# Splitting of routed weights: one chunk per attention block and three per shared-expert block

### What is the reference?

```python
h = tok(x)                       # 3-level wavelet, gated
h = h + attn(layernorm(h))       # FFT attention: unit spectra, bind, cumsum, unbind
h = h + ffn(layernorm(h))        # 8 routed experts (top 2) and one shared expert
h = h + mix(layernorm(h))        # RWKV time mix and channel mix
h = h + ternary(layernorm(h))

def attn(x):
    query, keys, values = (unit_projection(x @ W.T + b) for W, b in qkv)
    s = cumsum(ifft(fft(keys) * fft(values)).real, axis=1)
    return ifft(fft(s) * conj(fft(query))).real

def ffn(xt):
    scores = softmax(xt @ gate_w.T)
    _, idx = top_k(scores + gate_b, 2)
    routed = sum(comb[e] * (swiglu((xt @ w1[e] + b1[e]) * (xt @ w3[e] + b3[e])) @ w2[e] + b2[e]) for e in range(8))
    return routed + swiglu((xt @ sw1 + sb1) * (xt @ sw3 + sb3)) @ sw2 + sb2
```

### What was edited?

Beside attention one chunk in each block is split (8 in all, ring of 2 buffers in place of 4); beside the shared expert three in each block (24 in all, ring of 3 in place of 2), after tiles 1, 2 and 3. The wait for the slot list and its load stay with chunk 10, which is now in block 3 of the shared stage and was in block 5.

```diff
-        split = WeightSplit(nc, ctx, sem, a, scratch, "_a", 0, E * NJ // 2, 4)
+        split = WeightSplit(nc, ctx, sem, a, scratch, "_a", 0, NB, 2)
...
-                for k in range(3):
-                    split.load(sp, k)
+                split.load(sp, 0)
                 for k in range(split.count):
-                    if k + 3 < split.count:
-                        split.load(sp, k + 3)
+                    if k + 1 < split.count:
+                        split.load(sp, k + 1)
                     split.store(sp, k)
...
-                    for c in range(2):
-                        split.high(act, 2 * parity + c, 16 * (i - parity))
+                    split.high(act, parity, 16 * (i - parity))
...
-                    for c in range(2):
-                        split.low(dve, 2 * parity + c, 2 * i + c)
+                    split.low(dve, parity, i)
...
-        split = WeightSplit(nc, ctx, sem, a, scratch, "_s", E * NJ // 2, E * NJ // 2, 2)
+        split = WeightSplit(nc, ctx, sem, a, scratch, "_s", NB, E * NJ - NB, 3)
...
-                split.load(sp, 0)
-                split.load(sp, 1)
+                for k in range(3):
+                    split.load(sp, k)
                 for k in range(split.count):
                     split.store(sp, k)
-                    if k + 2 < split.count:
-                        split.load(sp, k + 2)
-                    if k % 2 == 0 and k >= 2:
-                        store_rows(k // 2 - 1)
+                    if k + 3 < split.count:
+                        split.load(sp, k + 3)
+                    if k % 3 == 0 and k >= 3:
+                        store_rows(k // 3 - 1)
                     if k == 10:
...
                         act_tile(act, u, s, i, j, bias, first, second)
-                        if j % 2:
-                            split.high(act, j // 2, 32 * i)
+                        if j:
+                            split.high(act, j - 1, 32 * i)
...
                         dve_tile(dve, u, s, i, j, bias, first)
-                        if j % 2:
-                            split.low(dve, j // 2, 2 * i + j // 2)
+                        if j:
+                            split.low(dve, j - 1, 3 * i + j - 1)
                         if j == LAG - 1 and not first:
                             results(i - 1)
```

### What did one profiled run look like?

One profiled execution on the slowest core, in us unless ns is written; L12 is line 12 of the kernel. 1 busy time (PEld: TensorE's weight loads), 2 busy tenths in 40 slices (PEclk: granted clock), 3 DMA queues, 4 the chain that ended last, 5 costly groups with the idle time before them and its releaser, 6 DMA issues. The chain is left out here.

```text
span 1984.7 us, 29840 instructions
## 1 busy us (share of the span) xinstructions
PE 1601.3 (81%) x9792; PEld 1354.2 (68%) x9792; DVE 1494.4 (75%) x2955; ACT 1019.5 (51%) x1686; POOL 378.9 (19%) x299
## 2 busy tenths in 40 slices
PE   1056775558999789999999999759996488986998
PEld 1023443457888679999999999724553377875887
DVE  8958999666877757777777776659998377775776
ACT  0039887223444335444444444448885445453876
POOL 0110000006700014334333343200000143240000
PEclk9567887559999989999999999979998699997999
DMA  6244343414665483526543254230000100000001
GB/s 184 71 175 143 124 144 121 145 54 94 132 202 151 144 351 69 152 48 195 147 140 88 57 161 152 31 90 0 0 0 0 48 1 0 0 0 1 13 31 43
DMA packets 104274, 183.63 MB, mean 93 GB/s; under 512 B 27409, under 2 KB 82449, under 8 KB 99553
## 3 DMA queue, kind: packets, MB, share of 16 engines
q1 hardware_dynamic: 87136, 161.69, 24.8%
q0 software_dynamic: 17024, 20.53, 6.1%
HBM read 269.41 MB, written 70.14 MB: 171 GB/s over the span
## 5 line engine op out<-in xcount | busy, mean ns | idle before, releaser
L110 PE MATMUL p_r<-xs_hi,w_r 128*128 128x256 f32 x1248 | 355.2, 285 | 1.4 <-DVE xs_lo L1878 1.4
L112 PE MATMUL p_r<-xs_hi,w_r 128*128 128x256 f32 x1248 | 351.7, 282 | 0.0
L111 PE MATMUL p_r<-xs_lo,w_r 128*128 128x256 f32 x1248 | 351.7, 282 | 0.0
L110 PEld LDWEIGHTS p_r<-xs_hi,w_r 128*128 128x128 f32 x1248 | 235.6, 189 | 1.8 <-DVE xs_lo L1878 1.8
L111 PEld LDWEIGHTS p_r<-xs_lo,w_r 128*128 128x128 f32 x1248 | 235.7, 189 | 0.0
L112 PEld LDWEIGHTS p_r<-xs_hi,w_r 128*128 128x128 f32 x1248 | 235.6, 189 | 0.0
L1850 ACT ACTIVATE lin_r<-p_r,b 128x256 f32<-128x256 f32 x312 | 130.2, 468 | 147.1 <-issue 127.1
L1752 POOL DMA_INDIRECT h_acc<-y_out,slot_token x78 | 127.0, 1628 | 357.8 <-ACT y_out L1838 304.4
L2062 PE MATMUL p_j<-xa,wm_f 128*128 128x512 f32 (+1 forms) x384 | 168.8, 597 | 1.8 <-ACT gate L2152 1.8
L1905 DVE SCALAR_TENSOR_TENSOR g_r<-p_r,b,lin_r 128x256 f32<-128x256 f32 x156 | 68.3, 479 | 89.2 <-ACT lin_r L1850 89.1
L2062 PEld LDWEIGHTS p_j<-xa,wm_f 128*128 128x128 f32 x384 | 72.8, 191 | 89.6 <-issue 89.3
(11 more groups left out here) (394 smaller groups left out, 4704.7 us busy)
## 6 DMA issues: line engine op xcount, KB each, us to landing
w_r<-w_split SPq DMA_DIRECT2D x78, 2048.0 KB
w_r<-w_split SPq DMA_DIRECT2D x39, 1024.0 KB
w_split<-chunk_a SPq DMA_DIRECT2D x16, 1024.0 KB, 5.3
w_split<-chunk_s SPq DMA_DIRECT2D x16, 1024.0 KB, 4.1
chunk_a<-in_w SPq DMA_DIRECT2D x16, 512.0 KB, 3.7
chunk_s<-in_w SPq DMA_DIRECT2D x16, 512.0 KB
b<-in_b_out SPq DMA_DIRECT2D x39, 128.0 KB, 2.0
h<-in_x SPq DMA_DIRECT2D x4, 1024.0 KB, 8.0
```

The source lines that it names most:

```text
L110: pe.matmul(out, w_hi, m_hi, start=(first and k == 0), stop=False)
L111: pe.matmul(out, w_hi, m_lo, start=False, stop=False)
L112: mm = pe.matmul(out, w_lo, m_hi, start=False, stop=(last and k == n - 1))
```

### How long did it take before?

| | before |
|---|---|
| median of the timed runs | 1991.56 us |
| the profiled execution | 1986.48 us, span 1984.7 us |
| TensorE busy | 1601.3 us, 81% |
| VectorE busy | 1494.4 us, 75% |
| ScalarE busy | 1019.5 us, 51% |
| chunks beside attention, first and last `low` start | 160.8 and 349.0 us |
| chunks beside the shared expert, first and last `low` start | 468.8 and 683.9 us |

### What happened to the run time?

New time over old: 1.0107, so slower.

The changed kernel takes 2014.31 us (median of 4 runs, 2012.02 to 2014.53) against 1992.99 us for the kernel before (4 runs, 1990.04 to 1996.52): the ratio is 1.0107, with a 95% interval of 1.0094 to 1.0119. It is 21.3 us slower. The forecast was 1989.6 us.

What follows compares the result with a forecast made beforehand. A loop of TensorE and ScalarE was taken to set attention's blocks; in the shared stage TensorE was busy 28.38 of 29 us. Sum: 1991.6 - 2.6 (attention's ends) + 0.6 (late loads) = 1989.6 us, range 1983 to 1995 us.

Steps and rivals of the forecast that it cites:

- I allow 0.6 us for a few late loads, as the DMA share of 0.52 rises: Shared stage: with eight chunks more, a few loads come late as the DMA share rises, adding 0.6 us.
- The extra work in the shared stage is free: Shared stage: eight chunks more, 1.49 us of VectorE each, fit into waits it has now; TensorE stays busiest, no time added.
- The slower rival that the forecast named: Shared blocks, third tile: extra subtraction delays VectorE, TensorE waits for its banks, 11.9 us added, about 2001 us; chance of slower 0.15.
- The steady attention blocks give nothing: Steady attention blocks, about 27.1 us: one copy (1.2 us) and one subtraction (1.44 us) less only lengthen waits; period stays.
- The two ends of attention give 2.6 us: Attention's first and last blocks: 1.2 us saved in block 0 (ScalarE) and 1.4 us in block 7 (VectorE), together 2.6 us.
- The reason given for block 0: Attention block 0: ScalarE runs without a pause through its copies and squares, so half of 2.41 us goes, 1.2 us.

### Why was the prediction wrong?

The time came out at 2014.31 us where 1989.6 us (1983 to 1995) was forecast, and the ratio to the kernel before was 1.0107 (1.0094 to 1.0119).

**The main cause.** In the first 90 us of the shared stage GpSimd lists the slots of the routed tokens with 64 indirect writes (DMA transfers whose target rows are read from a table). While they run, the DMA engines of the changed kernel move 123 GB/s instead of the 236 GB/s that they move in the same stretch with the writes left out, and a chunk's store takes 12.8 us to land instead of 4.6. At three chunks in each block of 28.9 us, each chunk has 9.6 us; loads were issued 13 to 21 us apart. The chunks came late, and ScalarE, which must copy them in its fixed order between the tiles, stood still for 33.4 us in five places, against 2.0 us before. The shared stage became 28.1 us longer in the trace. With the indirect writes and the wait for their end left out, and nothing else changed, the kernel took 1985.38 us against 1986.89 us for the kernel before (ratio 0.9994, 0.9984 to 1.0004), with no wait for a load. With the writes moved to the second half of the stage, the waits moved there too (34.2 us, all after 620 us), and the kernel took 2020.44 us.

**The step that failed: "I allow 0.6 us for a few late loads, as the DMA share of 0.52 rises".** The term was the right one, and its size was off by more than 40 times: it came out near 28 us in the trace. The forecast gave no working for the 0.6 us but the DMA share of 0.52, which is that of a block at 595 to 624 us (155 GB/s), when the indirect writes were long over. The stretch that mattered was in the same trace: in the kernel before, at 470 to 543 us, the share was 0.64 at 134 GB/s, a store took 10.4 us to land, and SyncE waited up to 17.5 us for one. A chunk is 640 KB loaded and 1280 KB stored, and the rows of h are 512 KB, so two chunks ask for 4352 KB in a block of 28.9 us, 154 GB/s, and three for 6272 KB, 222 GB/s. The kernel before had nearly used up its slack there; its one wait for a load, 2.0 us, was the sign.

**The extra work in the shared stage is free: nearly right.** The forecast had VectorE take up eight subtractions more in waits that it has anyway. VectorE went to 23.99 of 29 us in late blocks (forecast 24.3) and TensorE stayed at 28.38. With the indirect writes left out, it is 224.5 us from the stage's first copy of a chunk to its last addition, against 223.0 before the change: 1.5 us for the eight chunks, where the forecast had nothing. The stage's last tile shows them: from the last matmul of the expert's first layer to the last addition it is 10.5 us instead of 8.6, and the granted clock of TensorE in these stretches is 0.75 instead of 1.00. The slower rival that the forecast named, 11.9 us for the added subtractions, did not happen; the slower time came by another way.

**The steady attention blocks give nothing: right.** TensorE and ScalarE wait on each other in a loop of 27.2 us that the copy is not part of. One copy less made ScalarE's wait for the projection longer by as much as the copy had taken (0.61 to 1.76 us), and VectorE's wait for the squares grew from 0.25 to 1.33 us. The four blocks after block 0 took 107.0 to 107.8 us in the four traces with one chunk in each block, and 106.9 and 108.1 us in the two with two.

**The two ends of attention give 2.6 us: not refuted.** Between the first two traces the end of the stage came only 0.5 us earlier, but two traces can't settle so little. From the stage's first copy to its last addition the two traces with two chunks in each block took 212.6 and 215.0 us, and the four with one took 211.9, 210.6, 210.9 and 212.2 us: 2.4 us less in the mean, with a spread as large. The reason given for block 0 was not exact. ScalarE was said to run there without a pause; it waits for the last two projections, 0.82 and 2.03 us with two chunks and 0.93 to 1.71 us with one, and in the four traces with one chunk these waits are the longer the lower the granted clock of TensorE from 157 to 165 us: 0.93 us at 0.80, 1.07 at 0.76, 1.56 at 0.64 and 1.71 at 0.60. In block 7 the subtraction is 1.4 us shorter, and 0.4 us of that goes into a longer wait of VectorE for the last matmuls. With attention put back as it was and the shared stage left at three chunks, the kernel took 2009.14 us, 22.3 us over the kernel before in the same runs, so this part decides nothing.

The Trainium skill, in "DMA: Bandwidth & Descriptors", section "Queues, rings and completion order", says that each DMA engine takes turns between its queues, packet by packet. The trace agrees that the queue of GpSimd slows that of SyncE. But between 470 and 543 us the packets of the indirect writes have a share of only 2.4% in the engines' time, and the chunks' queue has 66.1% of it for 8.88 MB, against 65.5% for 17.17 MB with the writes left out. So each byte of a chunk takes twice as long, and the time that the writes' own packets take does not explain that. The Trainium skill, in the section "Specifications" of "DMA: Bandwidth & Descriptors", gives 512 B as the least transfer for full rate; the elements of the indirect writes are 8 bytes. Whether their size is the reason, or their number, or their 64 completions, was not tried: why they slow the other queue stays open.

### What carries over to other kernels?

When work moves from a stage where it looks expensive to one where an engine has room, size the transfers that go with it in the worst stretch of the new place, not in a typical one: look for an indirect stream that runs beside them, and compare the time that each transfer has with the longest wait of the queue there. Work that is done ahead of its need, but stands in the fixed order of an engine between steps that are urgent, turns a late load into a stall of everything. If a scatter is moved or spread to make room, count what waits for its end as well: here that took back 10.5 of the 20.3 us that spreading had won.

### What did the runs show of the hardware?

- 64 indirect writes of 128 elements of 8 bytes halve what the other queue moves while they run: with three chunks in each block, 236 GB/s without them and 123 GB/s with them, at nearly the same DMA share (0.66 and 0.69). The writes themselves are 0.05 MB in that stretch. A busy share of DMA is no measure of the rate that is left; it even passes 1, as from 603 to 608.5 us of the changed kernel's trace, where it is 1.43 at 98 GB/s.
- Spread out, at 8 writes in each block, they hold three chunks in a block up far less: 9.5 us of waits in the stage, where one dense run of them makes 33.4 us.
- The load of the slot list is only 78 KB, but from 598 to 612 us of the changed kernel's trace, where it runs, there are 10068 packets of under 512 B. SyncE's issue right behind it takes 6.4 us; a like issue otherwise takes about 0.4 us. With the indirect writes spread it takes 9.7 us.
- The same attention code ran from 157 to 165 us at a granted clock of 0.60, 0.64, 0.76 and 0.80 in four traces, and ended its first copy to last addition in 210.6 to 212.2 us. A gain of 1 or 2 us in this stage can't be read from two traces.
